# The last stage follows the tiles in their block and works on flat runs in eight pieces

### Which function is being tuned?

```python
# before it: h = patch embedding; h = h + attention; h = h + feed-forward; h = h + attention  (64, 37, 256)
xt = layernorm(h).reshape(-1, 256)                       # 2368 tokens
probs = softmax(xt @ Wr + br)                            # 16 experts
w, idx = top_k(probs, 2)
w = w / clip(sum(w), 1e-9)
comb = zeros((2368, 16)).at[rows, idx].add(w)
hid = gelu(einsum('td,edh->teh', xt, W1) + b1)           # 16 x 256 x 512
o = einsum('teh,eho->teo', hid, W2) + b2
h = h + xt + einsum('teo,te->to', o, comb)               # (64, 37, 256), the result
```

### What does the change do?

The last stage has no block of its own any more: its loads, additions and stores stand behind the tiles in the programs of SyncE, VectorE and ScalarE. SyncE and ScalarE each wait for all scatters, instead of GpSimd. The residual in DRAM is now 2,368 rows in the order of the tokens, and the weighted rows are two such arrays. The stage reads each as one flat array that is cut into 128 equal runs, one per partition, and each run into eight pieces of 592 elements. The tower stores a batch's residual in two transfers, since its last column has 98 rows. Four rows of tables follow the new order, and the zeros for the padding rows are no longer stored. A helper `route_space` takes over five allocations unchanged.

```diff
@@ -76,6 +76,8 @@
...
+PIECES = 8
+PIECE = B * T * D // P // PIECES
@@ -145,10 +147,10 @@
 def build(nc, d, out):
     h0 = nc.dram_tensor("tokens_d", (B * T + P, D), F32, kind="Internal").ap()
-    base_d = nc.dram_tensor("base_d", (COLS, R, D), F32, kind="Internal").ap()
+    base_d = nc.dram_tensor("base_d", (B * T, D), F32, kind="Internal").ap()
     xn_d = nc.dram_tensor("xn_d", (XROWS + P, D), F32, kind="Internal").ap()
     tags_d = nc.dram_tensor("tags_d", (TAGS, TAG), F32, kind="Internal").ap()
-    weighted_d = nc.dram_tensor("weighted_d", (2 * XROWS + BUCKETS * P, D), F32, kind="Internal").ap()
+    weighted_d = nc.dram_tensor("weighted_d", (2 * B * T + BUCKETS * P, D), F32, kind="Internal").ap()
     with ExitStack() as ctx:
         def sb(name, shape, dt=F32):
             return ctx.enter_context(nc.sbuf_tensor(name, shape, dt))
...
@@ -375,8 +381,6 @@
         sp.dma_start(h0[B * T:B * T + P, :], zero[:, :]).then_inc(filled, 16)
         sp.dma_start(xn_d[XROWS:XROWS + P, :], zero[:, :]).then_inc(filled, 16)
         sp.dma_start(tags_d.rearrange("(a b) n -> a (b n)", b=P), d.tags_init).then_inc(filled, 16)
-        sp.dma_start(weighted_d[0:2 * COLS * R, :].rearrange("(a b) n -> a b n", b=J * R)[:, J * R - 1, :],
-                     zero[0:2 * NB, :]).then_inc(filled, 16)
...
@@ -539,7 +543,7 @@
             body(EITERS - 1, True)
             for c in cs:
                 sp.wait_ge(c.stored, 16 * stores(c, EITERS))
-            sp.wait_ge(filled, 16 * 5)
+            sp.wait_ge(filled, 16 * 4)
             sp.wait_ge(split_out, 16 * 3)
@@ tower: SIGNALS, store, end of sync_program, vector_program @@
-        h_loaded=16, base_stored=16, xn_stored=16,
+        h_loaded=16, base_stored=32, xn_stored=16,
...
@@ -805,8 +809,11 @@
         def store(c, it):
             wait(sp, c, it, "base", 1)
             col = it * (CTX * J) + c.s * J
-            sp.dma_start(base_d[col:col + J, :, :].rearrange("j p n -> p j n"),
-                         c.base[:, :, :]).then_inc(c.sem["base_stored"], 16)
+            row = it * (CTX * NT) + c.s * NT
+            sp.dma_start(base_d[row:row + (J - 1) * R, :].rearrange("(j p) n -> p j n", p=R),
+                         c.base[:, 0:J - 1, :]).then_inc(c.sem["base_stored"], 16)
+            sp.dma_start(base_d[row + (J - 1) * R:row + NT, :],
+                         c.base[0:NT - (J - 1) * R, J - 1, :]).then_inc(c.sem["base_stored"], 16)
             sp.dma_start(xn_d[R * col:R * (col + J), :].rearrange("(j p) n -> p j n", p=R),
                          c.xh2[1][:, :, :]).then_inc(c.sem["xn_stored"], 16)
@@ -823,13 +830,13 @@
             store(a, it)
         store(b, ITERS - 1)
         for c in cs:
-            sp.wait_ge(c.sem["base_stored"], 16 * (ITERS + 1))
+            sp.wait_ge(c.sem["base_stored"], 32 * (ITERS + 1))
             sp.wait_ge(c.sem["xn_stored"], 16 * ITERS)
     def vector_program(v):
         for c in cs:
-            v.memset(c.am2[:, :], 0.0).then_inc(c.sem["base_stored"], 16)
+            v.memset(c.am2[:, :], 0.0).then_inc(c.sem["base_stored"], 32)
             v.memset(c.yt[:, :, NT:NTP], 0.0)
             for i in range(NI):
                 v.tensor_copy(c.v[:, i, :, DH:DV], k.value_mask[:, :].unsqueeze(2))
...
-            wait(v, c, it, "base_stored", 16)
+            wait(v, c, it, "base_stored", 32)
@@ -1491,12 +1498,14 @@
     ew1 = sb("ew1", [P, E, 2, EH])
     ew2 = sb("ew2", [P, E, EH // P, D])
     eb2 = sb("eb2_all", [P, E, D])
-    base = sb("base", [R, COLS, D])
+    base = sb("base", [P, PIECES, PIECE])
     tile_b1 = sb("tile_b1", [P, EH // P, TILES])
     tile_expert, tile_loads = sb("tile_expert", [1, TILES], I32), sb("tile_loads", [1, TILES], I32)
     x_rows, to_rows = sb("x_rows", [P, TILES], U32), sb("to_rows", [P, TILES], U32)
     weight = sb("pair_weight", [P, TILES])
     before_base = base[:, :, :].rearrange("p c n -> p (c n)")
+    taken = ew1[:, :, :, :].rearrange("p e f n -> p (e f n)")
+    got = [[taken[:, (2 * b + n) * PIECE:(2 * b + n + 1) * PIECE] for n in range(2)] for b in range(PIECES)]
     b1_rows, expert_no, tile_no = before_base[0:E, 0:EH], sb("expert_no", [E, 1]), sb("tile_no", [1, TILES])
     nt, na, nb_ = sb("n_tiles", [1, E]), sb("tiles_a", [1, E]), sb("tiles_b", [1, E])
     bucket0 = sb("bucket0", [1, E])
@@ -1506,7 +1515,11 @@
     tile_is, bucket_of = sb("tile_is", [E, TILES]), sb("bucket_of", [TILES, 1], U32)
     tile_tags = before_base[0:TILES, EH + 2 * TILES * E:EH + 2 * TILES * E + P * TAG]
     ew1_loaded, ew2_loaded, eb_loaded, t_loaded = (sem(n) for n in ("ew1_loaded", "ew2_loaded", "eb_loaded", "t_loaded"))
-    base_in = sem("base_in")
+    base_in, added, stored = sem("base_in"), sem("added"), sem("out_stored")
+    got_in = [sem(f"got_in{b}") for b in range(PIECES)]
+    in_pieces = lambda rows: rows.rearrange("r n -> (r n)").rearrange("(p b n) -> p b n", p=P, b=PIECES)
+    weighted_pieces = [in_pieces(weighted_d[B * T * n:B * T * (n + 1), :]) for n in range(2)]
+    out_pieces = in_pieces(out.rearrange("b t n -> (b t) n"))
     step, experts_known, rows_known, row_turned = (sem(n) for n in ("step", "experts_known", "rows_known", "row_turned"))
     row_ready, tile_spread, tile_chosen, tile_b1_mm = (sem(n) for n in ("row_ready", "tile_spread", "tile_chosen",
                                                                         "tile_b1_mm"))
@@ -1532,6 +1545,9 @@
     XB = 4
     xb = [sb(f"mx{n}", [P, D]) for n in range(XB)]
     x_in = [sem(f"x_in{n}") for n in range(XB)]
+
+    def load_weighted(eng, b, n):
+        eng.dma_start(got[b][n], weighted_pieces[n][:, b, :]).then_inc(got_in[b], 16)
     with nc.Block() as block:
         @block.sync
@@ -1548,8 +1564,13 @@
                 if e == 0:
                     sp.dma_start(eb2[:, :, :], d.b2.unsqueeze(0).broadcast_to([P, E, D])).then_inc(eb_loaded, 16)
             sp.wait_ge(tags_ready, 3)
-            sp.dma_start(base[:, :, :], base_d.rearrange("c r n -> r c n")).then_inc(base_in, 16)
+            sp.dma_start(base[:, :, :], in_pieces(base_d)).then_inc(base_in, 16)
             sp.wait_ge(base_in, 16)
+            for c in cs:
+                sp.wait_ge(c.o_out, 16 * (TILES // 2))
+            for b in range(PIECES):
+                load_weighted(sp, b, 0)
+            sp.wait_ge(stored, 16 * PIECES)
         @block.gpsimd
         def _(g):
@@ -1574,8 +1595,6 @@
                 g.wait_ge(c.o_ready, i // 2 + 1)
                 g.indirect_dma_start(weighted_d, bass.IndirectOffsetOnAxis(ap=to_rows[:, i:i + 1], axis=0),
                                      c.o[:, :], None).then_inc(c.o_out, 16)
-            for c in cs:
-                g.wait_ge(c.o_out, 16 * (TILES // 2))
         @block.tensor
         def _(t):
@@ -1669,6 +1688,13 @@
                 if i > 0:
                     weigh(i - 1)
             weigh(TILES - 1)
+            for c in cs:
+                a.wait_ge(c.o_out, 16 * (TILES // 2))
+            for b in range(PIECES):
+                load_weighted(a, b, 1)
+            for b in range(PIECES):
+                a.wait_ge(added, 2 * b + 2)
+                a.dma_start(out_pieces[:, b, :], base[:, b, :]).then_inc(stored, 16)
         @block.vector
         def _(v):
@@ -1760,50 +1786,13 @@
                     fixed_w1(i + 2)
                     turned_x(i + 2)
                 add_b2(i)
-
-
-    taken = ew1[0:R, :, :, :].rearrange("p e f n -> p (e f n)")
-    got = [[taken[:, (2 * b + n) * J * D:(2 * b + n + 1) * J * D] for n in range(2)] for b in range(NB)]
-    got_in = [sem(f"got_in{b}") for b in range(NB)]
-    added, stored = sem("added"), sem("out_stored")
-    out_rows = out.rearrange("b t n -> (b t) n")
-    last_rows = NT - (J - 1) * R
-    with nc.Block() as block:
-        def load(eng, b, n):
-            rows = (n * COLS + J * b) * R
-            eng.dma_start(got[b][n].rearrange("p (j n) -> p j n", j=J),
-                          weighted_d[rows:rows + J * R, :].rearrange("(j p) n -> p j n", p=R)).then_inc(got_in[b], 16)
-
-        @block.sync
-        def _(sp):
-            for b in range(NB):
-                load(sp, b, 0)
-            sp.wait_ge(stored, 16 * 2 * NB)
-
-        @block.vector
-        def _(v):
-            for b in range(NB):
-                sums = base[:, J * b:J * b + J]
+            v.wait_ge(base_in, 16)
+            for b in range(PIECES):
                 v.wait_ge(got_in[b], 32)
                 for n in range(2):
-                    v.tensor_tensor(sums, got[b][n].rearrange("p (j n) -> p j n", j=J), sums, ALU.add)\
-                        .then_inc(added, 1)
+                    v.tensor_tensor(base[:, b, :], got[b][n], base[:, b, :], ALU.add).then_inc(added, 1)
                     if n == 0:
                         v.wait_ge(added, 2 * b + 1)
-
-        @block.scalar
-        def _(a):
-            for b in range(NB):
-                load(a, b, 1)
-            for b in range(NB):
-                a.wait_ge(added, 2 * b + 2)
```

(23 more changed lines are left out.)

### What did one profiled run look like?

The page is one execution under the profiler, slowest core; times in us unless marked ns, Lnnn a source line. Parts: engine busy times, 40 slices in busy tenths (PEclk is TensorE's granted clock), DMA queues, the critical chain, the costliest instruction groups (busy, mean ns, idle before and its releaser), DMA issues. The chain is left out here.

```text
span 1109.3 us, 18384 instructions
## 1 busy us (share of the span) xinstructions
PE 814.1 (73%) x6591; PEld 671.1 (60%) x6591; DVE 689.0 (62%) x1526; ACT 453.0 (41%) x1030; POOL 306.1 (28%) x374
## 2 busy tenths in 40 slices
PE   7576487379997379997379889448941899999940
PEld 6565266267766267766267767346731798999930
DVE  2678286978495977496877468886745333333315
ACT  1211244735544736554636544444420343444410
POOL 1344221020331010331010240106752454555410
PEclk9688599679999669999669889758965899999975
DMA  8641100000010000020000010000017894222217
GB/s 284 191 133 29 37 23 2 0 1 2 23 45 1 1 1 1 2 66 2 1 1 2 12 34 1 1 1 1 3 44 233 284 291 154 73 72 73 71 37 252
DMA packets 54774, 68.88 MB, mean 62 GB/s; under 512 B 9571, under 2 KB 46595, under 8 KB 54415
## 3 DMA queue, kind: packets, MB, share of 16 engines
q1 hardware_dynamic: 37468, 46.10, 13.0%
q0 software_dynamic: 6576, 13.79, 4.1%
q10 hardware_dynamic: 10642, 7.83, 2.3%
HBM read 50.69 MB, written 17.36 MB: 61 GB/s over the span
## 5 line engine op out<-in xcount | busy, mean ns | idle before, releaser
L1089 POOL TENSOR_TENSOR t_var<-t_mv,eps 99x3 f32<-99x3 f32 x32 | 6.2, 193 | 512.3 <-DVE t_mv L847 511.9
L1277 PE MATMUL ps<-t_xt,attn_w 128*128 128x296 f32 x384 | 109.7, 437 | 3.1 <-DVE t_region L855 3.1
L1617 PE MATMUL ps<-mxt,mw 128*128 128x128 f32 x832 | 103.1, 278 | 0.0
L1617 PEld LDWEIGHTS ps<-mxt,mw 128*128 128x128 f32 x832 | 98.8, 195 | 0.1
L1630 PE MATMUL ps<-ew,mht 128*128 x416 | 98.3, 380 | 0.7 <-ACT mht L1655 0.7
L1277 PEld LDWEIGHTS ps<-t_xt,attn_w 128*128 128x128 f32 x384 | 75.4, 202 | 30.5 <-issue 5.3
L1630 PEld LDWEIGHTS ps<-ew,mht 128*128 128x128 f32 x416 | 75.1, 190 | 9.0 <-issue 0.8
L1357 PEld LDWEIGHTS ps<-t_v,t_pt 111*64 111x64 f32 (+1 forms) x1536 | 71.2, 125 | 11.7 <-issue 6.1
L1357 PE MATMUL ps<-t_v,t_pt 111*64 111x51 f32 (+3 forms) x1536 | 76.9, 214 | 0.5
L1575 POOL DMA_INDIRECT weighted_d<-mo,to_rows x52 | 51.7, 995 | 91.3 <-ACT mo L1663 91.3
L1655 ACT ACTIVATE mht<-ps,tile_b 128x128 f32<-128x128 f32 x208 | 59.2, 368 | 43.0 <-PE ps L1617 43.0
(11 more groups left out here) (218 smaller groups left out, 1762.3 us busy)
## 6 DMA issues: line engine op xcount, KB each, us to landing
ew<-in_W SPq DMA_DIRECT2D x32, 512.0 KB, 4.7
x<-in_x SPq DMA_DIRECT2D x6, 1152.0 KB, 8.3
t_h_in<-tokens_d SPq DMA_DIRECT2D x8, 297.0 KB
base_d<-t_qf SPq DMA_DIRECT2D x8, 297.0 KB
xn_d<-t_xh SPq DMA_DIRECT2D x8, 297.0 KB
base<-base_d SPq DMA_DIRECT2D x1, 2376.0 KB
ew<-weighted_d SPq DMA_DIRECT2D x8, 297.0 KB
ew<-weighted_d ACTq DMA_DIRECT2D x8, 297.0 KB
```

The source lines that it names most:

```text
L1277: mm = t.matmul(c.ps[:, bank, 0:NT], w[:, which, i, P * f:P * f + P], c.xt[:, i, 0:NT], start=(i == 0), stop=(i == 1))
L1617: mm = t.matmul(c.ps[:, 1, P * m:P * m + P], c.w1[:, f, P * m:P * m + P], c.xt[:, f, :], start=(f == 0), stop=(f == 1))
```

### How fast was the old version?

| | us |
|---|---|
| median of 3 runs | 1114.75 |
| lowest, highest | 1112.47, 1116.2 |
| the profiled execution, its own time | 1111.69 |
| its span in the profile | 1109.3 |
| first load of the last stage, from the span's start | 1078.58 |
| PE busy | 814.1 (73%) |
| DVE busy | 689.0 (62%) |
| bytes moved over the span | 68.88 MB, mean 62 GB/s |

### Faster or slower?

The edit saved 1.5% of the run time.

| | before | changed |
|---|---|---|
| median of 6 runs, us | 1115.38 | 1099.44 |
| lowest, highest, us | 1112.47, 1116.89 | 1094.23, 1102.55 |
| the profiled execution, its own time, us | 1111.69 | 1101.92 |
| its span, us | 1109.3 | 1100.0 |

The changed kernel takes 0.9845 of the time before, with a 95% interval of 0.9821 to 0.987. On 1115.38 us that is 17.3 us less, between 14.5 and 20.0; the two medians lie 15.9 us apart. The forecast was 9.8 us less.

What follows compares the result with a forecast made beforehand. The prediction took the last stage, overlapping no tiles, to be transfer-bound at some 265 GB/s after an empty 9.6 us. Gains 8.5 + 1.4 + 0.4 - 0.5 = 9.8 us, from 1114.75 to 1105.0 us; range 1100.5 to 1109.5 us.

Steps and rivals of the forecast that it cites:

- The boundary: Between the last scatter and the last stage's first load: waiting for the scatters themselves takes off 8.5 of 9.6 us.
- the empty 9.6 us: Stretch from the last scatter's landing near 1069.0 to the first load at 1078.58 us, said to hold no compute or traffic.
- The transfers: Last stage's loads and stores: 128 equal runs of 2,368 bytes raise 265 to some 280 GB/s, saving 1.4 us.
- The additions: Last stage on VectorE: sixteen additions shrink from 768 to 592 elements under the transfers; only the last pair counts, 0.4 us.
- The tower's second store: Residual stored with two transfers instead of one; only the last such store can delay a block's end, about 0.5 us lost.

### Why was the prediction wrong?

The sum named the two places where the time lay, and missed the size of the second. It said 1105 us, with a range down to 1100.5; the measured median is 1099.44 us. The gain has two causes of about equal size: the last stage no longer waits for the end of a block (9.5 us), and its transfers lie on 128 partitions instead of 99, which with shorter additions takes 8.6 us off the stage, where 1.8 were forecast.

**The boundary: 8.5 us off the gap between the last scatter and the first load.** Right in mechanism, a little low. The gap between the start of the last scatter and the first load went from 12.0 to 2.47 us, that is 9.5. With the last stage in the tiles' block and nothing else changed, the kernel took 1104.53 us beside 1115.28. The prediction called the empty 9.6 us "the end of one block, the hand-over between the engines and the start of the next"; nearly all of it is one instruction, the drain of GpSimd at the block's end, 9,107 ns after scatters that had already landed. The hand-over is 0.2 us. The drain doesn't vanish: it takes 10,331 ns in the changed kernel, beside the loads.

**The transfers: from 265 to some 280 GB/s, 1.4 us.** This is the step that failed. The rate went to about 395 GB/s and the stage from 30.7 to 22.1 us, 8.6 less (1.4 and 0.4 were forecast). The prediction read the DMA share of 0.75 as "the engines were not fully busy", expected "a modest gain" from it, and gave no reason for 280 rather than more; it did not ask whether some of the 16 engines stood idle. Longer runs are not the main cause: the kernel before with 99 runs of 3,072 bytes in a transfer instead of 297 of 1,024 had a stage of 31.6 us, and the changed kernel with runs halved to 1,184 bytes one of 23.8 us. Shorter additions alone are not the cause either: with the changed kernel's stage cut to 110 partitions they took 0.77 us each as well, and the stage 27.7 us.

The main cause of this half of the gain is the partitions that a transfer is laid on, 128 instead of 99, and it acts in two ways.

First, their number decides how many DMA engines work. The share was 0.75 on 99 partitions, and 1.13 when the stage of the kernel before was cut to 96 of them. It was 1.04 on 128, and 0.71 when the stage of the changed kernel was cut to 110 (for 14% fewer bytes the stage then took 5.6 us more). The Trainium skill ("DMA: Bandwidth & Descriptors", section "Why a DMA increments its semaphore by 16 and not by 1") says that a transfer is split over the largest number of engines, up to 16, that divides the slowest dimension of its source and of its destination: 11 for 99 and 110, 16 for 96 and 128. The traces agree: 0.71 against 1.04 is 10.9 of 16, and 0.75 against 1.13 is 10.6.

Second, all engines busy is not yet the rate. With the stage cut to 96 partitions the rate stayed at 266 to 276 GB/s while loads ran; at 266 each busy engine moved, by the share, 14.7 GB/s instead of 21.7. So a second limit lay close above the first in the kernel before, and the stage gained only 3.8 us and the whole time nothing clear. Part of that limit is which partitions are reached: with the changed kernel's loads and stores cut to 64 partitions, of equal runs and bytes, the DMA engines moved 205 to 207 GB/s on partitions 0 to 63 and 275 to 313 on partitions 32 to 95. The Trainium skill ("SBUF — State Buffer", section "Door 1: The DMA port swizzle") says that partitions 0 to 63 reach eight of sixteen ports and 64 to 127 the other eight. The traces of the 64 partitions agree with that in direction.

They don't give the 266 by themselves. If the 64 partitions of the lower half were all that held the 96, those would go at 206 x 96 / 64 = 309 GB/s, an estimate from the run on partitions 0 to 63. Its runs had 2,368 bytes and those on 96 partitions 1,024; halving the runs of the changed kernel cost a tenth of the rate (360 to 367 instead of 390 to 406), and with such a tenth the estimate is near 280. No run changed only the one or the other on 96 partitions, so how the second limit divides stays open.

**The additions: 0.4 us.** The prediction left them "under the transfers" but for the last pair. That doesn't hold in the changed kernel: after the first pair of loads VectorE never waits again, and its additions run for 12.53 us almost without a pause, with the last stores behind them.

```profile
DVE base L1793 <- DMA ew<-weighted_d: 7.5, 1, 7.5
```

From the first load to the first addition it was 4.9 us and is 4.2, from there to the end of the last addition 18.6 and 12.5, and from there to the end of the span 7.2 and 5.4. In the middle part the sixteen additions shrank from 0.97 to 0.77 us each, 3.2 us in all, and 2.9 us of waits between them went. At 0.97 us sixteen additions take 15.5 us, so without the shorter ones the faster transfers could not have brought the middle part to 12.5. The DMA engines were full over the same time (1.04), so both paced the stage, and how the 8.6 us divide between them was not measured.

**The tower's second store: 0.5 us against.** It cost nothing at the end of the tower. From the last residual store to the first transfer of the next phase it is 14.75 us in both traces (819.78 to 834.53, and 823.26 to 838.01), since GpSimd's scatters and its drain end last there. Whether it costs something inside the tower is not shown: the last store came at 819.8 to 821.1 us in the four kernels with one transfer, and at 820.1 to 824.7 in the six with two.

**What the sum left out.** The gap and the stage come to 9.5 + 8.6 = 18.1 us, and 17.3 (14.5 to 20.0) were measured, 15.9 between the medians. The spans of the two profiled executions differ by only 9.3 us, because the changed kernel's last scatter starts 8.9 us later (1075.45 against 1066.58): 3.5 us of it are there when the experts' phase begins, and 5.4 come in the tiles. Part of that is the luck of which execution was profiled: the one of the kernel before took 3.7 us less than its median, and the one of the changed kernel 2.5 us more than its own.

Some may have been given back in the tiles: while the residual's load is in flight the DMA engines now move 423 GB/s, and a gather of rows beside it made TensorE wait 3.95 us, where the waits near that load were 0.64 and 0.47 us before, and the clock fell to 0.73 of full after it. Over the tiles TensorE waited 12.1 us for gathers instead of 8.3. The five kernels that load the residual as long runs on 128 partitions waited 12.1 to 12.7 us; the five that load it on 99 partitions, the kernel before among them, or as short runs on 128, waited 7.8 to 10.3. But the same five were slower in the tower already, where no such load runs: from the sixth residual store to the seventh they took 166.3 to 166.4 us, and the others 164.1 to 164.4. So something besides this load sets them apart, and that the load is the cause, and its price in the whole time, stay open.

### What carries over to other kernels?

When the DMA share stands flat at a fraction such as 0.75 while engines wait for loads, ask how many of the 16 engines each transfer is split over before asking for longer runs, and whether its partitions load both halves of SBUF alike; 128 equal runs settle both. When transfers get faster, look whether the compute beside them becomes the next limit. A block's end behind GpSimd's indirect DMAs can cost 9 us after the last one has landed: let the engines that go on wait for the scatters themselves, inside the block. A load made faster off the path may make small transfers beside it wait; that is not shown here beyond doubt.

### What did the runs show of the hardware?

- GpSimd's drain after the 104 indirect DMAs of the tiles took 9,107 ns where GpSimd had first waited for them to land (in the kernel before and in three kernels whose stage also had a block of its own), and 10,331 ns in the changed kernel and in the kernel before with only its last stage moved into the tiles' block, where it had not. At the end of the tower, after scatters of tags, it took 3,494 ns. In the kernel before, TensorE, VectorE and ScalarE drained in 0.4 to 1.7 us at the end of the tiles.
- Stores out of 96 partitions went at 367 GB/s in the same kernel in which the loads into them, alone or with stores mixed in, stayed at 266 to 276:

```profile
1086.00:1089.00 3.00, 0.00 (x0) 0.00 (x0) 1.74 (x2) 0.00 (x0) 0.00 (x0) 0.50 1.13 276
```

- The stall of one gather beside the faster residual load, with two windows of the changed kernel that hold the load and its end. In the second the granted clock is 0.73, so TensorE was for a part of it at the lower of its levels, after it had stood idle for 3.95 us:

```profile
917.00:923.00 6.00, 3.95 (x26) 3.40 (x26) 2.12 (x5) 2.16 (x6) 2.46 (x3) 1.00 1.07 423
923.00:929.00 6.00, 4.08 (x21) 3.90 (x22) 0.88 (x2) 0.66 (x3) 1.53 (x2) 0.73 0.50 187
```

and the instruction that waited, from its timeline:

```profile
924.92 0.44 PE L1627 MATMUL ps<-ident,mx 128*128 128x128 f32 x2 [3.95 <-DMA mx<-xn_d,x_rows]
```
